# Edge loop of a graph layer in steps of twelve chunks, with members and the first type tile compared by tensor_scalar

## The chip, the cores and the metric

One core of a Trainium2 chip runs the kernel. The metric is the device time of one execution, in microseconds (us). Five engines work side by side, each with a queue of its own: TensorE (PE; its weight loads are PEld), VectorE (DVE), ScalarE (ACT), GpSimd (POOL) and SyncE (SP, here only for DMA). They wait for each other through semaphores.

## The reference

A layer of a graph network on x of 12,500 nodes by 256. With h = relu(layernorm(x)), for each of 200,000 edges (sorted by dst):

```python
h_src = h_hc[src]
r_uv = r_hc[edge_type]                       # 500 relation rows
m = clifford_linear(h_src * r_uv, msg_w, msg_b)
gate = sigmoid(r_uv @ gate_w.T + gate_b)
norm = max(deg_src[src] * deg_dst[dst], 1.0) ** (-0.5)
h_agg = segment_sum(m * gate * norm, dst)
out = x + clifford_linear(h_hc + h_agg, upd_w, upd_b)
```

The linear map of the message doesn't depend on the edge. So the kernel sums h[src] * gated_rel[type] over the edges of a node first, and multiplies by one combined matrix afterwards.

## The kernel before, in words

Three stages follow one another. `prepare` counts the degrees, normalises the rows and stores the scaled rows of h (257 floats each) as `h_tab` in DRAM. `stage_4` is the edge loop. `stage_5` multiplies the sums by the matrix and stores. The change is in `stage_4`; `prepare` only has sizes adapted to it.

The edges are cut into 1,568 chunks of 128, one edge per partition. A step of the loop handles BODY = 8 chunks, in two groups (g) of GRP = 4, each of two pairs (q = 0 to 3); there are 196 steps. What happens to a chunk:

- **Gather (GpSimd, L813).** An indirect DMA fetches the 128 rows of `h_tab` that the chunk's `src` names into `hrow`. The indices are cast ahead by ScalarE (`indices`, L843). Before the gathers of a pair GpSimd waits for `low_ready` of the same pair of the step before (L822), because `hrow` has one set of 8 places. Nothing but the wait, a semaphore increment and the gathers stands in GpSimd's queue.
- **Type one-hots.** SP loads the types of a group, the same 512 half-precision numbers into every partition (`typ_b`, L788). The 500 types fill KT = 4 tiles of 128. Tiles 0 to 2 of `one` are compared by VectorE (`tensor_scalar` is_equal with `rel_id`, L982); tile 3 is made by ScalarE as relu(1 - |id - type|), an Abs (L865) and a Relu (L870).
- **Relation rows (TensorE, `relate`, L918).** For each chunk 4 tiles x 2 halves (high and low part of the table) = 8 matmuls of 258 columns gather the gated relation row of each edge into `ps_rel`, which has two buffers of two chunks. `relate` of a pair waits for `msg_ready` of the pair two before (L914).
- **Product (VectorE, `multiply`, L991).** hrow = ps_rel * hrow, for a pair at a time (514 elements); it waits for the gathered rows and for `relate`.
- **Split.** ScalarE rounds the product to float32r (`high`, L859), VectorE subtracts it from the product (`low`, L995, `rest`). Both read `hrow`.
- **Members (ScalarE).** `member` is the one-hot of the edge's node place within the 128-node window: Abs with a bias from `place` (L849, the address computed from the step) and Relu (L853).
- **Sum over nodes (TensorE, `add`, L933).** member times high and low: 2 matmuls per chunk, into `ps_sum` of the group.
- **Into the accumulator (VectorE, `add`, L1009).** Two scalar_tensor_tensor per group add `ps_sum` to the one or two node tiles of `acc` (masks split the window); the tile number is loaded into a register.

The order of the work is written out by hand, engine by engine, in each engine's `step`: TensorE does relate(0), add(2) of the step before, relate(1), add(3) of the step before, relate(2), add(0), relate(3), add(1). VectorE and ScalarE weave their parts for the next step between those of this one. The loops run two steps to an iteration. If a flag says that a group of edges spans more than a window, a `general` path runs instead; it doesn't here.

## Time and profile before

| what | value |
|---|---|
| median of three runs | 2644.46 us (2644.32 to 2644.64) |
| the profiled execution | 2641.88 us |
| its span, first to last instruction | 2640.2 us |
| mean granted TensorE clock | 0.98 |
| busy: PE, PEld | 2359.2 us (89%), 2213.0 (84%) |
| busy: DVE, ACT, POOL | 2125.5 (81%), 2023.7 (77%), 1841.9 (70%) |
| gathers, first start to last start | 340.8 to 2511.6 us |
| last stage | 2522 to 2640.2 us |

The span is the time between the first and the last instruction of one profiled execution; the execution's own time is 1.7 us more. Busy shares are averages over the three stages. A group of instructions has its count, its busy time and the duration of one, and then the time that its engine stood idle just before its instructions, with what ended it. "issue" is idle time for which the profile shows no releaser. In a timeline, a row with x2 covers two instructions that follow each other. The records of two instructions of one engine can overlap by some tens of nanoseconds, so an engine's cadence is read from starts.

### The profile page before, as it was taken

The numbers are of one execution on the slowest core, as the hardware profiler recorded it, in microseconds if no ns is written. First come the engines' busy times: TensorE is split into PE (matmuls) and PEld (weight loads), VectorE is DVE, ScalarE is ACT, GpSimd is POOL, SyncE is SP. The second block draws the span as 40 slices with busy tenths as digits, with TensorE's granted clock in tenths as the row PEclk, the third lists the DMA queues.
The fourth block names the chain that finished last, engine by engine and source line by source line (L and its number), as shares of the span: only waits on it lengthen the run. The fifth ranks groups of instructions, "written<-read, shape, count | busy, mean of one in ns | idle before, by whom it ended". The sixth has DMA issues, their size and how long they took to land. (4 is left out here: it accounts for less than half of the span.)

```text
span 2640.2 us, 66043 instructions
## 1 busy us (share of the span) xinstructions
PE 2359.2 (89%) x18581; PEld 2213.0 (84%) x18581; DVE 2125.5 (81%) x4032; ACT 2023.7 (77%) x5015; POOL 1841.9 (70%) x1726
## 2 busy tenths in 40 slices
PE   5799679999999999999999989899999989999999
PEld 4687478888888888888888888888888888888877
DVE  8987668888888888888888888888888788788877
ACT  5845668888888888888888878788888878788855
POOL 6422577777777777777777777777777777777712
PEclk8699889999999999999999999999999999999999
DMA  9012644444444444444444444444444444444466
GB/s 280 21 56 92 218 115 119 118 120 119 118 119 118 119 119 119 120 118 122 120 120 118 118 115 120 119 119 119 119 121 117 118 115 120 118 118 119 116 192 212
DMA packets 196298, 328.70 MB, mean 125 GB/s; under 512 B 35689, under 2 KB 142581, under 8 KB 196273
## 3 DMA queue, kind: packets, MB, share of 16 engines
q0 software_dynamic: 78864, 219.23, 31.3%
q1 hardware_dynamic: 108813, 101.65, 13.9%
q10 hardware_dynamic: 8596, 7.52, 0.9%
q8 instruction: 12, 0.20, 0.0%
q14 instruction: 13, 0.11, 0.0%
HBM read 287.72 MB, written 40.55 MB: 124 GB/s over the span
## 5 line engine op out<-in xcount | busy, mean ns | idle before, releaser
L813 POOL DMA_INDIRECT hrow<-h_tab,idx x1568 | 1665.7, 1062 | 508.3 <-issue 449.1
L918 PE MATMUL ps_rel<-table,one 128*128 128x258 f32 x12544 | 1646.8, 284 | 34.5 <-ACT one L870 34.4
L918 PEld LDWEIGHTS ps_rel<-table,one 128*128 128x128 f32 x12544 | 1564.1, 190 | 50.5 <-issue 50.5
L991 DVE TENSOR_TENSOR hrow<-ps_rel,hrow 128x514 f32<-128x514 f32 x784 | 539.2, 688 | 409.5 <-DMA hrow<-h_tab,idx 394.5
L859 ACT CAST high<-hrow 128x514 fp32r<-128x514 f32 x784 | 488.4, 623 | 393.3 <-DVE hrow L991 392.6
L933 PE MATMUL ps_sum<-high,member 128*128 128x258 f32 x1568 | 436.5, 299 | 189.8 <-DVE low L995 188.8
L982 DVE TENSOR_SCALAR one<-typ_b,rel_id 128x512 fp32r<-128x512 f16 x1176 | 538.9, 485 | 3.5 <-DMA typ_b<-typ_row 3.5
L849 ACT ACTIVATE member<-iota,place 128x128 fp32r<-128x128 f32 x1568 | 537.7, 390 | 0.0
L995 DVE TENSOR_TENSOR low<-hrow,high 128x514 fp32r<-128x514 f32 x784 | 536.7, 685 | 0.1
L933 PEld LDWEIGHTS ps_sum<-high,member 128*128 128x128 f32 x1568 | 297.2, 190 | 246.7 <-issue 246.0
L933 PE MATMUL ps_sum<-low,member 128*128 128x258 f32 x1568 | 410.0, 282 | 0.0
L853 ACT ACTIVATE member<-member 128x256 fp32r<-128x256 f32 x784 | 327.8, 418 | 24.8
L1009 DVE SCALAR_TENSOR_TENSOR acc<-ps_sum,mask,acc 128x258 f32 x784 | 341.3, 475 | 0.7 <-issue 0.5
L933 PEld LDWEIGHTS ps_sum<-low,member 128*128 128x128 f32 x1568 | 295.6, 189 | 0.0
L865 ACT ACTIVATE one<-typ_b,rel_id 128x512 fp32r<-128x512 f16 x392 | 277.6, 708 | 2.8 <-DMA typ_b<-typ_row 2.8
L870 ACT ACTIVATE one<-one 128x512 fp32r<-128x512 f32 x392 | 245.0, 625 | 0.0
L485 POOL TENSOR_TENSOR work<-work,acc 128x512 f32<-128x512 f32 x49 | 62.6, 1278 | 153.6 <-ACT work L407 153.6
L606 DVE TENSOR_TENSOR one_lo<-ps_iota,src_lo 128x2048 bf16<-128x2048 bf16 x98 | 119.1, 1215 | 19.4 <-PE ps_deg L513 19.3
L513 PE MATMUL ps_deg<-one_hi,one_lo 128*128 128x98 bf16 x1568 | 96.7, 224 | 21.8 <-DVE one_hi L610 21.8
L513 PEld LDWEIGHTS ps_deg<-one_hi,one_lo 128*128 128x128 bf16 x1568 | 88.4, 107 | 28.8 <-DVE one_hi L610 27.8
L549 PE MATMUL turn<-upd_k,work 128*128 128x256 f32 x392 | 110.8, 405 | 0.0
L407 ACT COPY work<-turn 128x512 f32<-128x512 f32 x49 | 28.7, 585 | 98.7 <-PE turn L549 93.8
(126 smaller groups left out, 1146.1 us busy)
## 6 DMA issues: line engine op xcount, KB each, us to landing
typ_b<-typ_row SPq DMA_DIRECT2D x392, 128.0 KB, 3.1
hrow<-h_tab,idx POOLq DMA_INDIRECT x1568
base_out<-work SPq DMA_DIRECT2D x49, 256.0 KB, 2.2
acc<-in_x SPq DMA_DIRECT2D x6, 1792.0 KB, 14.9
h_tab<-acc SPq DMA_DIRECT2D x9, 899.5 KB, 5.4
row<-base_out SPq DMA_DIRECT2D x14, 512.0 KB, 4.1
out<-done_row POOLq DMA_DIRECT2D x14, 512.0 KB, 4.7
row<-base_out SPq DMA_DIRECT2D x14, 384.0 KB, 3.6
```

The lines of the kernel that those rows point to most:

```text
L813: nc.gpsimd.indirect_dma_start(rows, None, dram[table], bass.IndirectOffsetOnAxis(ap=index, axis=0)).then_inc(landed, 16)
L849: nc.scalar.activation(member[:, c, :], t["iota"][:, :], ACT.Abs, bias=t["place"][:, ds(i * BODY + c, 1)], scale=-1.0).then_inc(distance, 1)
L853: nc.scalar.activation(pair, pair.bitcast(F32), ACT.Relu, bias=1.0, scale=-1.0)
L859: nc.scalar.copy(high[:, places(q), 0:z.DX], hrow[:, 2 * q:2 * q + 2, :]).then_inc(high_ready[q], 1)
L865: nc.scalar.activation(one[:, g, z.KT - 1, :], typ_b[:, g, :], ACT.Abs, bias=t["rel_id"][:, z.KT - 1:z.KT], scale=-1.0).then_inc(typ_off[g ...
L870: nc.scalar.activation(one[:, g, z.KT - 1, :], one[:, g, z.KT - 1, :].bitcast(F32), ACT.Relu, bias=1.0, scale=-1.0).then_inc(one_last[g], 1)
L918: mm = nc.tensor.matmul(ps_rel[q % 2][:, c, 0:z.DM], one[:, g, k, ((q % 2) * 2 + c) * P:((q % 2) * 2 + c + 1) * P], t["table"][:, k, a, :] ...
L933: mm = nc.tensor.matmul(ps_sum[g][:, 0:z.DM], member[:, 2 * q + c, :], half[:, 2 * q + c, :], start=(q % 2 == 0 and c == 0 and a == 0), st ...
L982: last = nc.vector.tensor_scalar(one[:, g, k, :], typ_b[:, g, :], t["rel_id"][:, k:k + 1], None, ALU.is_equal)
L991: nc.vector.tensor_tensor(rows, ps_rel[q % 2][:, :, 0:z.DX], rows, ALU.mult).then_inc(msg_ready[q], 1)
L995: nc.vector.tensor_tensor(low[:, places(q), 0:z.DX], hrow[:, 2 * q:2 * q + 2, :], high[:, places(q), 0:z.DX].bitcast(F32), ALU.subtract).t ...
L1009: nc.vector.scalar_tensor_tensor(out=nodes, in0=ps_sum[g][:, 0:z.DM], scalar=t["mask"][:, n, ds(2 * i + g, 1)], in1=nodes, op0=ALU.mult, o ...
```

## The change

A step handles 12 chunks (GRP = 6), in four trios (TRI = 3) instead of four pairs, so there are 131 steps; in the last one only the trios that hold edges are worked: 130 x 4 + 1 = 521 trios, 1,563 chunks.

- `hrow` has two sets, for even and odd steps; GpSimd waits for the multiply of two steps before (`msg_ready`) instead of `low_ready` of the step before. Indices are cast two steps ahead.
- The product stays in PSUM: `multiply` writes into `ps_rel` (two buffers of three banks); the split and the subtraction read it there, and `relate` waits for `low_ready` of the trio two before instead of `msg_ready`.
- Members move from ScalarE to VectorE: one `tensor_scalar` is_equal per chunk, on an f16 iota kept as 5 rows of 26 (28 apart), into two sets of 130 columns, of which matmuls read 128.
- Type tile 0 stays on VectorE, one `tensor_scalar` of 768 elements per group, on `typ_b` kept as 3 rows of 256 (258 apart). Tiles 1 to 3 are all made by ScalarE: three Abs of 768 elements and one Relu over all three.
- The additions into `acc` are still two per group, now 6 chunks. The flat list of sources in `prepare` keeps its 1,568 columns under the name FLAT.

```diff
@@ -32,10 +32,12 @@
...
-GRP = 4
-BODY = 8
+GRP = 6
+BODY = 12
...
+ROWS = 5
+ROW = 26
...
-        self.PER = self.CH // self.NT
+        self.FLAT = self.NT * COUNT
...
                 nc.gpsimd.memset(t["eps"][:, :], EPS).then_inc(consts_set, 1)
-                nc.gpsimd.iota(t["iota"][:, :], [[1, P]], base=0, channel_multiplier=0,
+                nc.gpsimd.iota(t["iota"][:, :, 0:ROW], [[ROW, ROWS], [1, ROW]], base=0, channel_multiplier=0,
...
-        PAIRS = BODY // 2
+        TRI = 3
+        QS = BODY // TRI
         L = z.STEPS - 1
-        hrow = sb("hrow", [P, BODY, z.DX], F32)
+        TAIL = -(-(-(-z.E // P) - L * BODY) // TRI)
+        hrow = sb("hrow", [P, 2, BODY, z.DX], F32)
...
-        member = sb("member", [P, BODY, WIN], F32R)
-        typ_b = sb("typ_b", [P, 2, GRP * P], F16)
+        member = sb("member", [P, 2, BODY, ROWS * ROW], F32R)
+        typ_b = sb("typ_b", [P, 2, TRI, 2 * P + 2], F16)
...
-        ps_rel = [ctx.enter_context(nc.psum_tensor(f"ps_rel{n}", [P, 2, 512], F32)) for n in range(2)]
+        ps_rel = [ctx.enter_context(nc.psum_tensor(f"ps_rel{n}", [P, TRI, 512], F32)) for n in range(2)]
...
+        HALF = (z.STEPS - 2) // 2
         def over_steps(eng, step):
-            step(0, 0, True, False)
-            with eng.Fori(0, (L - 1) // 2) as j:
-                step(2 * j + 1, 1, False, False)
-                step(2 * j + 2, 0, False, False)
-            step(L, L % 2, False, True)
+            for n in range(2):
+                step(n, n, n // 2)
+            with eng.Fori(1, HALF) as j:
+                for n in range(2):
+                    step(2 * j + n, n, j)
+            for n in range(2 * HALF, z.STEPS):
+                step(n, n % 2, n // 2)
...
         def with_step(q, i):
-            return q % PAIRS, i + 1 + q // PAIRS
+            return q % QS, i + 1 + q // QS
...
-                    at_least(sp, one_ready[g], i)
+                    at_least(sp, one_first[g], i)
...
-                    at_least(sp, one_last[g], i)
+                    at_least(sp, type_off[g], i)
...
-                    sp.dma_start(typ_b[:, g, :], dram["typ_row"][ds(i * (BODY * P) + g * GRP * P, GRP * P)].rearrange(
-                        "(a n) -> a n", a=1).to_broadcast((P, GRP * P))).then_inc(typ_in[g], 16)
+                    sp.dma_start(typ_b[:, g, :, 0:2 * P], dram["typ_row"][ds(i * (BODY * P) + g * GRP * P, GRP * P)].rearrange(
+                        "(a r n) -> a r n", a=1, r=TRI).to_broadcast((P, TRI, 2 * P))).then_inc(typ_in[g], 16)
...
-                    def step(i, odd, first, last):
-                        for k in range(BODY):
-                            if k % GRP == 0:
-                                pool.wait_ge(idx_ready[k // GRP], i + 1)
-                            if k % 2 == 0:
-                                at_least(pool, low_ready[k // 2], i)
-                                hold(pool, passed[0])
-                            gather(hrow[:, k, :], "h_tab", idx[:, odd, k // GRP, k % GRP:k % GRP + 1], h_in[k // 2])
+                    def step(i, odd, before):
+                        for q in range(live(i)):
+                            if q % 2 == 0:
+                                pool.wait_ge(idx_ready[q // 2], i + 1)
+                            at_least(pool, msg_ready[q], i - 1)
+                            hold(pool, passed[0])
+                            for k in range(TRI * q, TRI * q + TRI):
+                                gather(hrow[:, odd, k, :], "h_tab", idx[:, odd, k // GRP, k % GRP:k % GRP + 1], h_in[odd][q])
                     over_steps(pool, step)
...
-                    def indices(i, odd, g):
-                        for q in range(2 * g, 2 * g + 2):
-                            at_least(act, h_in[q], 32 * (i - 1))
+                    def indices(i, g):
+                        odd = i % 2 if isinstance(i, int) else g_odd[0]
                         nc.scalar.copy(idx[:, odd, g, :], t["src16"][:, ds(i * BODY + g * GRP, GRP)]).then_inc(idx_ready[g], 1)
...
-                    def members(i, q):
-                        at_least(act, summed[q], i)
-                        for c in (2 * q, 2 * q + 1):
-                            nc.scalar.activation(member[:, c, :], t["iota"][:, :], ACT.Abs,
-                                                 bias=t["place"][:, ds(i * BODY + c, 1)], scale=-1.0).then_inc(distance, 1)
-                        pair = member[:, 2 * q:2 * q + 2, :]
-                        act.wait_ge(distance, (i * PAIRS + q) * 2 + 2)
-                        nc.scalar.activation(pair, pair.bitcast(F32), ACT.Relu, bias=1.0, scale=-1.0)
+                    g_odd = [0]
                     def split(i, q):
                         at_least(act, summed[q], i)
                         act.wait_ge(msg_ready[q], i + 1)
-                        nc.scalar.copy(high[:, places(q), 0:z.DX], hrow[:, 2 * q:2 * q + 2, :]).then_inc(high_ready[q], 1)
...
+                        nc.scalar.copy(high[:, places(q), 0:z.DX], ps_rel[q % 2][:, :, 0:z.DX]).then_inc(high_ready[q], 1)
+                    def distances(i, g):
                         act.wait_ge(typ_in[g], 16 * i + 16)
                         at_least(act, rel_ready[2 * g + 1], i)
-                        nc.scalar.activation(one[:, g, z.KT - 1, :], typ_b[:, g, :], ACT.Abs,
-                                             bias=t["rel_id"][:, z.KT - 1:z.KT], scale=-1.0).then_inc(typ_off[g], 1)
-                    def last_onehots(i, g):
-                        act.wait_ge(typ_off[g], i + 1)
-                        nc.scalar.activation(one[:, g, z.KT - 1, :], one[:, g, z.KT - 1, :].bitcast(F32), ACT.Relu,
-                                             bias=1.0, scale=-1.0).then_inc(one_last[g], 1)
-                    def step(i, odd, first, last):
-                        if not last:
-                            indices(i + 1, 1 - odd, 0)
-                            indices(i + 1, 1 - odd, 1)
+                        for k in range(1, z.KT):
+                            last = nc.scalar.activation(one[:, g, k, :].rearrange("p (r n) -> p r n", r=TRI), typ_b[:, g, :, 0:2 * P], ACT.Abs,
+                                                        bias=t["rel_id"][:, k:k + 1], scale=-1.0)
+                        last.then_inc(type_off[g], 1)
...
+                    def onehots(i, g):
+                        act.wait_ge(type_off[g], i + 1)
+                        part = one[:, g, 1:z.KT, :]
+                        nc.scalar.activation(part, part.bitcast(F32), ACT.Relu, bias=1.0, scale=-1.0).then_inc(one_ready[g], 1)
+                    def step(i, odd, before):
+                        g_odd[0] = odd
                         split(i, 0)
-                        last_onehots(i, 1)
-                        members(i, 1)
-                        split(i, 1)
...
-                            last_distances(i + 1, 0)
-                        split(i, 2)
-                        if not last:
-                            last_onehots(i + 1, 0)
-                        members(i, 3)
-                        split(i, 3)
-                        if not last:
-                            members(i + 1, 0)
...
+                        if exists(i, 2):
+                            onehots(i, 1)
+                        if exists(i, 1):
+                            split(i, 1)
+                        if exists(i + 2):
+                            indices(i + 2, 0)
+                        if exists(i + 1):
+                            distances(i + 1, 0)
+                        if exists(i, 2):
+                            split(i, 2)
+                        if exists(i + 1):
+                            onehots(i + 1, 0)
+                        if exists(i, 3):
+                            split(i, 3)
+                        if exists(i + 2, 2):
+                            indices(i + 2, 1)
+                        if exists(i + 1, 2):
+                            distances(i + 1, 1)
...
                         if q % 2 == 0:
+                            pe.wait_ge(one_first[g], i + 1)
                             pe.wait_ge(one_ready[g], i + 1)
-                            pe.wait_ge(one_last[g], i + 1)
                         r, n = with_step(q - 2, i)
-                        at_least(pe, msg_ready[r], n)
-                        for c in range(2):
+                        at_least(pe, low_ready[r], n)
+                        for c in range(TRI):
...
-                    def add(i, q):
+                    def add(i, q, odd):
                         g = q // 2
+                        if q % 2 == 0:
+                            pe.wait_ge(member_ready[g], i + 1)
+                            at_least(pe, added[g], 2 * i)
                         pe.wait_ge(high_ready[q], i + 1)
                         pe.wait_ge(low_ready[q], i + 1)
-                        if q % 2 == 0:
-                            at_least(pe, added[g], 2 * i)
-                        for c in range(2):
+                        final = q % 2 == 1 or not exists(i, q + 1)
...
+                    def step(i, odd, before):
+                        first = isinstance(i, int) and i == 0
+                        for q in range(QS):
+                            if exists(i, q):
+                                relate(i, q)
+                            if q < 2:
+                                if not first:
+                                    add(i - 1, q + 2, 1 - odd)
+                            elif exists(i, q - 2):
+                                add(i, q - 2, odd)
...
-                    def onehots(i, g, tiles):
-                        if tiles[0] == 0:
-                            dve.wait_ge(typ_in[g], 16 * i + 16)
-                            at_least(dve, rel_ready[2 * g + 1], i)
-                        for k in tiles:
-                            last = nc.vector.tensor_scalar(one[:, g, k, :], typ_b[:, g, :], t["rel_id"][:, k:k + 1], None,
-                                                           ALU.is_equal)
-                        if tiles[-1] == z.KT - 2:
-                            last.then_inc(one_ready[g], 1)
-                    def multiply(i, q):
-                        dve.wait_ge(h_in[q], 32 * i + 32)
+                    def first_types(i, g):
+                        dve.wait_ge(typ_in[g], 16 * i + 16)
+                        at_least(dve, rel_ready[2 * g + 1], i)
+                        nc.vector.tensor_scalar(one[:, g, 0, :].rearrange("p (r n) -> p r n", r=TRI), typ_b[:, g, :, 0:2 * P],
+                                                t["rel_id"][:, 0:1], None, ALU.is_equal).then_inc(one_first[g], 1)
+                    def members(i, g, odd):
+                        at_least(dve, summed[2 * g + 1], i - 1)
+                        for k in range(g * GRP, (g + 1) * GRP):
+                            last = nc.vector.tensor_scalar(member[:, odd, k, :].rearrange("p (r n) -> p r n", r=ROWS), t["iota"][:, :, 0:ROW],
+                                                           t["place"][:, ds(i * BODY + k, 1)], None, ALU.is_equal)
+                        last.then_inc(member_ready[g], 1)
+                    def multiply(i, q, odd, before):
+                        dve.wait_ge(h_in[odd][q], 16 * TRI * before + 16 * TRI)
                         dve.wait_ge(rel_ready[q], i + 1)
-                        rows = hrow[:, 2 * q:2 * q + 2, :]
-                        nc.vector.tensor_tensor(rows, ps_rel[q % 2][:, :, 0:z.DX], rows, ALU.mult).then_inc(msg_ready[q], 1)
+                        product = ps_rel[q % 2][:, :, 0:z.DX]
+                        nc.vector.tensor_tensor(product, product, hrow[:, odd, places(q), :], ALU.mult).then_inc(msg_ready[q], 1)
                     def rest(i, q):
                         dve.wait_ge(high_ready[q], i + 1)
-                        nc.vector.tensor_tensor(low[:, places(q), 0:z.DX], hrow[:, 2 * q:2 * q + 2, :],
+                        nc.vector.tensor_tensor(low[:, places(q), 0:z.DX], ps_rel[q % 2][:, :, 0:z.DX],
                                                 high[:, places(q), 0:z.DX].bitcast(F32), ALU.subtract).then_inc(low_ready[q], 1)
...
+                    def step(i, odd, before):
+                        first = isinstance(i, int) and i == 0
+                        for q in range(QS):
+                            if exists(i, q):
+                                multiply(i, q, odd, before)
+                            if q % 2 == 0 and not first:
+                                add(i - 1, q // 2)
+                            if q % 2 == 1 and exists(i + 1, q - 1):
+                                first_types(i + 1, q // 2)
+                            if exists(i, q):
+                                rest(i, q)
+                            if q % 2 == 0 and exists(i + 1, q):
+                                members(i + 1, q // 2, 1 - odd)
+                    for g in range(2):
+                        first_types(0, g)
+                        members(0, g, 0)
...
-        sb(keep, "iota", [P, P], F32)
+        sb(keep, "iota", [P, ROWS, ROW + 2], F16)
```

## Rows read from the trace of the kernel before

**Rows 1.** By line: count | busy us, mean ns | idle before; then L813: min/median/max.

```profile
L813 POOL DMA_INDIRECT hrow<-h_tab,idx x1568 | 1665.7, 1062 | 508.3 <-issue 449.1 <-DVE low L995 56.9 <-ACT idx L843 2.3
L991 DVE TENSOR_TENSOR hrow<-ps_rel,hrow 128x514 f32<-128x514 f32 x784 | 539.2, 688 | 409.5 <-DMA hrow<-h_tab,idx 394.5 <-PE ps_rel L918 10.3
...
L813 POOL DMA_INDIRECT hrow<-h_tab,idx x1568: 940/947/1595, 340.8 to 2511.6; - x196
```

**Rows 2.** Timeline of VectorE and GpSimd (start us, duration us), 1003 to 1026 us.

```profile
1003.65 0.87 DVE L982 TENSOR_SCALAR one<-typ_b,rel_id 128x512 fp32r<-128x512 f16 x2
...
1004.12 1.23 POOL L813 DMA_INDIRECT hrow<-h_tab,idx  x1 [0.30 <-issue]
...
1005.53 0.69 DVE L991 TENSOR_TENSOR hrow<-ps_rel,hrow 128x514 f32<-128x514 f32 x1 [1.00 <-DMA hrow<-h_tab,idx]
...
1005.64 0.95 POOL L813 DMA_INDIRECT hrow<-h_tab,idx  x1 [0.30 <-issue]
...
1006.76 0.68 DVE L995 TENSOR_TENSOR low<-hrow,high 128x514 fp32r<-128x514 f32 x1
...
1006.89 1.36 POOL L813 DMA_INDIRECT hrow<-h_tab,idx  x1 [0.30 <-issue]
...
1025.21 0.95 POOL L813 DMA_INDIRECT hrow<-h_tab,idx  x1 [0.57 <-issue]
```

**Rows 3.** Line L982 (min/median/max), then groups by line of VectorE and ScalarE.

```profile
L982 DVE TENSOR_SCALAR one<-typ_b,rel_id x1176: 466/478/723, 342.8 to 2507.5; 128x512 fp32r<-128x512 f16 x196
...
L995 DVE TENSOR_TENSOR low<-hrow,high 128x514 fp32r<-128x514 f32 x784 | 536.7, 685 | 0.1
...
L688 DVE TENSOR_TENSOR one_lo<-dst,one_hi 128x1568 f32<-128x1568 int16 x1 | 1.8, 1791 | 0.0
...
L849 ACT ACTIVATE member<-iota,place 128x128 fp32r<-128x128 f32 x1568 | 537.7, 390 | 0.0
...
L402 ACT COPY work<-turn 128x512 f32<-128x512 f32 x49 | 29.0, 591 | 0.9 <-PE turn L538 0.9
```

**Rows 4.** Timeline of ScalarE, VectorE and TensorE, 1049 to 1053 us.

```profile
1049.01 0.28 PE L933 MATMUL ps_sum<-high,member 128*128 128x258 f32 x1
...
1049.44 0.71 ACT L865 ACTIVATE one<-typ_b,rel_id 128x512 fp32r<-128x512 f16 x1
...
1050.06 0.63 ACT L859 CAST high<-hrow 128x514 fp32r<-128x514 f32 x1
...
1050.28 0.68 DVE L995 TENSOR_TENSOR low<-hrow,high 128x514 fp32r<-128x514 f32 x1
...
1050.59 0.62 ACT L870 ACTIVATE one<-one 128x512 fp32r<-128x512 f32 x1
...
1050.88 0.87 DVE L1009 SCALAR_TENSOR_TENSOR acc<-ps_sum,mask,acc 128x258 f32 x2
...
1051.41 0.28 PE L933 MATMUL ps_sum<-high,member 128*128 128x258 f32 x1
...
1051.68 0.69 DVE L991 TENSOR_TENSOR hrow<-ps_rel,hrow 128x514 f32<-128x514 f32 x1
...
1052.46 0.62 ACT L859 CAST high<-hrow 128x514 fp32r<-128x514 f32 x1 [0.21 <-DVE hrow L991]
```

**Rows 5.** Timeline of the edge loop's first and last microseconds.

```profile
342.77 2.07 DVE L982 TENSOR_SCALAR one<-typ_b,rel_id 128x512 fp32r<-128x512 f16 x5 [3.47 <-DMA typ_b<-typ_row]
...
348.19 0.69 DVE L991 TENSOR_TENSOR hrow<-ps_rel,hrow 128x514 f32<-128x514 f32 x1 [3.35 <-PE ps_rel L918]
...
2517.47 1.52 DVE L995 TENSOR_TENSOR low<-hrow,high 128x514 fp32r<-128x514 f32 x2
2517.64 0.62 ACT L859 CAST high<-hrow 128x514 fp32r<-128x514 f32 x1 [1.74 <-DVE hrow L991]
...
2520.61 0.88 DVE L1009 SCALAR_TENSOR_TENSOR acc<-ps_sum,mask,acc 128x258 f32 x2 [0.22 <-DVE acc L1009]
```

**Rows 6.** Line L666 of the first stage: duration min/median/max.

```profile
L666 DVE TENSOR_SCALAR acc<-acc x9: 1226/1228/2140, 249.5 to 288.0; 128x1792 f32<-128x1792 f32 x9
```

138 lines of the change are left out of this document (54 added, 84 removed).

## Prediction

> **What bounds the kernel now.** I read the groups of instructions by line first, because the edge loop is most of the span. In [rows 1] the indirect gathers of GpSimd (L813) are 1,568, one for each chunk of 128 edges; they run from 340.8 to 2511.6 us. They are busy for 1665.7 us and idle for 508.3 us, and 449.1 us of that idle time is "issue": the 0.30 us that GpSimd needs ahead of every gather. 1665.7 and 508.3 make 2174.0 us, which is the whole loop. So GpSimd never rests there, though its busy share looks low. The other side of it stands in the row of the multiply (L991): 394.5 of its 409.5 idle us end with the landing of a gathered row.
>
> Next I read the duration of one gather. The median is 947 ns, the longest 1595, the mean 1062 [rows 1]. The timeline shows what stretches one [rows 2]. The gather at 1004.12 starts under a pair of type comparisons (L982, 1003.65 to 1004.52) and takes 1.23 us. The one at 1006.89 starts under a `low` subtraction (L995, 1006.76 to 1007.44) and takes 1.36. The one at 1005.64 starts under a multiply (L991) and takes 0.95. L982 handles 512 elements in 478 ns, L995 514 in 685 [rows 3]: L982 runs at twice the rate. L995 has both its inputs in SBUF. L991 has one in PSUM and delays nobody. So two kinds of VectorE work hold up a gather that starts under them: the comparison at the fast rate, and the subtraction of two SBUF operands. Their price is (1062 - 947) ns x 1568 = 180 us.
>
> TensorE is the next resource: 20 matmuls, two chunks, lie between 1049.01 and 1051.41 [rows 4], so 1.20 us per chunk against GpSimd's 2174 / 1568 = 1.386.
>
> **The change, part by part.** I count a pair of trios (6 chunks); there are 521 trios, 1,563 chunks.
>
> *Gathers.* They write two sets of rows and wait for the multiply of two steps ago instead of `low`, so they can run 24 chunks ahead and nothing but their own pace holds them. The subtraction and the split now read the product from PSUM, so the two-SBUF-input case is gone. The type comparison reads 3 rows of 256 with gaps and writes one run of 768; `member` reads 5 rows of 26 and writes 130. I take both at the slow rate, hence without hold-up; the case against that is the first rival. GpSimd: 1563 x 0.947 = 1480, 1562 x 0.30 = 469, and 0.27 us more at each of 63 loop ends (the gather at 1025.21 waits 0.57 instead of 0.30 [rows 2]) = 17; together 1966 us, or 7.55 per pair.
>
> *TensorE.* The same ten matmuls per chunk: 7.2 us per pair. What is new is that `relate` waits for `low` of the trio two before, because the product lives in its PSUM buffer until then; its matmuls and the sums queued behind it wait with it.
>
> *VectorE.* The slow slope is (1791 - 685) / (1568 - 514) = 1.05 ns per element [rows 3]. Starts, not durations, fill an engine: L995 to L1009 is 0.60 us at 514 elements, so 0.87 for 771, and the multiply likewise; L1009 is 0.40 at 258, so it has a fixed part of 0.13 [rows 4]. A comparison of 768 is then 0.13 + 0.80 = 0.93, a member of 130 0.13 + 0.135 = 0.265. No row shows a member comparison: its bounds are 0.21 (the fixed part and half the elements) and 0.40 (the whole cadence of L1009, the only VectorE instruction of the loop with a computed address). I take 0.265, as L1009 with fewer elements is the nearest row. Per pair: two multiplies and two subtractions 3.5, one comparison 0.93, six members 1.59, one pair of L1009 0.80: 6.8 us, with room.
>
> *ScalarE.* It gives up the members, two Abs (390 ns each) and a Relu, and takes tiles 1 to 3 of the types. Abs goes from 390 ns at 128 elements to 710 at 512, 0.83 ns per element, and L865 to L859 is 0.62 [rows 3, 4], so an Abs of 768 is 0.83; the split (L859 to L870) is 0.53 at 514, so 0.10 of it is fixed, and the Relu over 2,304 elements is 0.10 + 1.91 = 2.01. The split is 0.53, plus 0.21 for 257 elements more, less 0.03 for reading PSUM (591 ns for 512 elements in L402 against 0.62 for L870): 0.71. Copies of six indices are 0.10. Per pair: 1.42 + 2.49 + 2.01 + 0.10 = 6.0 us, less than all others.
>
> *The ring across the two.* No engine's sum is the bound; the order is. Per pair ScalarE does split (odd), indices, three Abs, split (even), Relu; VectorE does multiply (even), L1009, subtract (even), six members, multiply (odd), comparison, subtract (odd). From one odd split to the next: split 0.71, indices 0.10, three Abs 2.49, the even split to the start of the subtraction 0.84 (a record of 0.80, and 0.04 to hand over, as from 2518.26 to 2518.30 [rows 5]), subtraction 0.87, six members 1.59, multiply 0.96 and 0.09 to hand over (1052.37 to 1052.46 [rows 4]) 1.05. The sum is 7.65 us per pair, just above GpSimd's 7.55 and TensorE's 7.2. With 24 matmuls (2.9 us), 0.4 to the multiply, and then split and subtraction, a PSUM buffer turns round in some 6.3 us of the 7.65, so the new wait for `low` stays covered; it would show if the pair fell under 7.2.
>
> *Ends.* Now the first multiply starts at 348.2, after type rows that land at 342.8 [rows 5]. Of those 5.4 us 1.4 are one Abs and a short Relu. Afterwards three Abs and the long Relu take 4.7 in their place, and eight more matmuls 1.0: 342.8 + 4.7 + 4.0 + 1.0 = 352.5, taken as 353. GpSimd's head start covers this. After the last multiply come 1.05, 0.84, 0.96 and the 2.5 us that the last sums and L1009 take now (2518.99 to 2521.49 [rows 5]): 5.35. Type loads become 261 of three 512-byte pieces each on SP's queue instead of 392; they are asked for a step ahead and are hidden; cover gone, each would cost a landing of about 3 us. What is before the loop and the last stage stay.
>
> **Sum.** 353 + 260 x 7.65 + 5.35 = 2347.4 against 2521.5 now: 174.1 us less. The profiled execution took 2641.9 us (span 2640.2); the median of the runs is 2644.5, 0.1% above. 2644.5 - 174.1 = 2470.4, **2470 us**. Of the 174, all but the 7 us of five fewer chunks is the hold-up of the gathers gone, cut short because the ring, not GpSimd, is now last.
>
> Reading PSUM instead of SBUF costs the subtraction nothing in this sum: L991 with its PSUM operand takes 688 ns, L995 from SBUF 685 [rows 1, 3]. The Trainium skill, "VectorE: DVE Perf Modes", section on the TRN2 errata, gives PSUM sources 62 cycles more of fixed time; at its 0.96 GHz that would be an estimated 0.065 us on the ring per pair and some 17 us on the total. The rows here differ from it, and I go by them.
>
> **Rivals.** *(A) The comparisons keep the fast rate.* L666 reads and writes 7 rows of 256 and takes 1226 ns for 1792 elements [rows 6], where the slow slope alone gives 1882. So an odd number of rows does not by itself end the fast rate. If the three or five rows of the output are counted like those of the input, the change does not do what its name says. A comparison is then 0.67 (two of three rows, 0.54, and 0.13), a member 0.21. The ring shrinks, but gathers are still held up: 180 us came with 538.9 + 536.7 = 1076 us of L982 and L995, 0.167 per us; 261 x 0.75 + 1563 x 0.30 = 665 us of fast records bring 111 us. GpSimd is last at 1966 + 111, and the time is 2440 (see B) + 111 = 2551. Against it: here the rows of the output touch, so that input (3 broken rows) and output (one run) differ, in L666 they do not. The Trainium skill, the same page, section "Mode 2×_2P", lets the fast mode in where the outermost dimensions are even, or odd and equal; L666 agrees with the second half, and no row shows odd against even.
>
> *(B) GpSimd still sets the pace,* because hand-overs overlap or members are nearer 0.21 (ring 7.3). The first gather stays at 340.8, 1966 us later the last has ended, 4.3 us after its end comes the last multiply (now from 2511.6 + 0.95 [rows 1] to 2516.9, 0.6 ahead of the subtraction at 2517.47 [rows 5]), then 5.35: 2316.5, 205 us less, 2440 us.
>
> *(C) Slower.* If L1009's 0.40 is what an instruction with a computed address takes to be issued, whatever its size, then six members take 2.4 us, the ring is 8.46 and the time 353 + 260 x 8.46 + 5.35 = 2558, 36 more than now: 2681 us. The point where it turns is a ring of 8.32, a member of 0.38. For it: twelve such instructions in a row, none of the kind now. Against: L849 on ScalarE also has a computed address, and its whole record is 0.39 us [rows 3].
>
> **How the numbers follow.** The forecast 0.58 (its own range 2445 to 2520, a member between 0.24 and 0.30), A 0.18, B 0.14, C 0.07, and 0.03 for what I don't see. The range goes from 2430 (B with every gather at its shortest, 940 ns) to 2585, which takes in A with a third more hold-up; left out are C and the far part of A and of the ring. A measurement of this kernel can tell about 0.2% (5 us) from no change. Faster 0.91, within it 0.02, slower 0.07.
>
> **What would show it.** Right: gathers with a mean near 0.95 us whatever VectorE does; a comparison record near 1.01 us and a member near 0.35; GpSimd waiting for the multiply now and then; 15.3 us per step; after an odd split three Abs back to back, and the even multiply's product waiting for them. Wrong: comparisons near 0.75 and stretched gathers (A); gathers back to back to the end and TensorE waiting for rows (B); members started each 0.4 us (C). TensorE waiting for `low` ahead of `relate` for long would break the step on the buffers.

## The result, and the profile after

| | before | after |
|---|---|---|
| median of the runs, us | 2644.39 (2642.38 to 2644.64, 4 runs) | 2445.49 (2443.78 to 2445.96, 4 runs) |
| span of the profiled execution, us | 2640.2 | 2442.1 |
| ratio to before | | 0.9248, 95% interval 0.9232 to 0.9264 |

The changed kernel is 198.9 us faster, where 174.1 was forecast (2445.5 against 2470). The gathers lost their hold-ups, and the ring of VectorE and ScalarE now sets the pace.

The page of the profile after, its part on busy time (us, share of the span, instructions):

```profile
PE 2316.0 (95%) x18531; PEld 2196.9 (90%) x18531; DVE 2202.0 (90%) x3895; ACT 1858.3 (76%) x2529; POOL 1653.7 (68%) x1721
```

Its groups of instructions by line: count, busy us, mean ns, then the engine's idle time before them and what ended it.

```profile
L824 POOL DMA_INDIRECT hrow<-h_tab,idx x1563 | 1478.1, 946 | 483.5 <-issue 464.2 <-ACT idx L854 19.4
...
L1004 DVE TENSOR_TENSOR ps_rel<-ps_rel,hrow 128x771 f32<-128x771 f32 x521 | 502.2, 964 | 16.5 <-PE ps_rel L926 6.3
L1008 DVE TENSOR_TENSOR low<-ps_rel,high 128x771 fp32r<-128x771 f32 x521 | 500.9, 961 | 118.9 <-ACT high L862 115.2
L996 DVE TENSOR_SCALAR member<-iota,place 128x130 fp32r<-128x130 f16 x1566 | 422.0, 339 | 0.0
...
L989 DVE TENSOR_SCALAR one<-typ_b,rel_id 128x768 fp32r<-128x768 f16 x261 | 261.8, 1003 | 3.8 <-DMA typ_b<-typ_row 3.8
```

Read the first row against the gathers of [rows 1]. The mean fell from 1062 to 946 ns, the median's own value. Busy time fell by 187.6 us and idle time by 24.8, so GpSimd's sum went from 2174.0 to 1961.6 us. The multiply (L1004 now) used to wait 394.5 us for landed rows. That is gone: it waits 16.5 us, and the subtraction waits 115.2 for ScalarE's `high`. The gathers' own line says how evenly they run (shortest, median, longest duration in ns):

```profile
L824 POOL DMA_INDIRECT hrow<-h_tab,idx x1563: 940/946/1206, 340.5 to 2298.9; - x196
```

One pair of trios in the timeline (start us, duration us):

```profile
1500.15 0.80 ACT L862 CAST high<-ps_rel 128x771 fp32r<-128x771 f32 x1 [1.46 <-DVE ps_rel L1004]
1500.85 0.20 ACT L854 CAST idx<-src 128x6 int32 x1
1500.94 2.59 ACT L869 ACTIVATE one<-typ_b,rel_id 128x768 fp32r<-128x768 f16 x3
...
1503.44 0.78 ACT L862 CAST high<-ps_rel 128x771 fp32r<-128x771 f32 x1
...
1504.25 0.96 DVE L1008 TENSOR_TENSOR low<-ps_rel,high 128x771 fp32r<-128x771 f32 x1 [0.46 <-ACT high L862]
...
1505.13 1.61 DVE L996 TENSOR_SCALAR member<-iota,place 128x130 fp32r<-128x130 f16 x6
...
1505.94 0.95 POOL L824 DMA_INDIRECT hrow<-h_tab,idx  x1 [0.30 <-issue]
...
1506.66 0.96 DVE L1004 TENSOR_TENSOR ps_rel<-ps_rel,hrow 128x771 f32<-128x771 f32 x1
...
1507.19 0.95 POOL L824 DMA_INDIRECT hrow<-h_tab,idx  x1 [0.30 <-issue]
...
1507.71 0.81 ACT L862 CAST high<-ps_rel 128x771 fp32r<-128x771 f32 x1 [1.46 <-DVE ps_rel L1004]
```

Follow the starts down: 0.70, 0.09, 2.50, 0.81, 0.88, 1.53 and 1.05 us, in all 7.56 from one odd split to the next. The two gathers are 1.25 us apart, so six take 7.50. The ring is last by 0.06 us. The loop's first multiply and its end:

```profile
352.52 0.97 DVE L1004 TENSOR_TENSOR ps_rel<-ps_rel,hrow 128x771 f32<-128x771 f32 x1 [4.78 <-PE ps_rel L926]
```

```profile
2318.94 0.97 DVE L1004 TENSOR_TENSOR ps_rel<-ps_rel,hrow 128x771 f32<-128x771 f32 x1 [1.00 <-PE ps_rel L926]
...
2323.04 0.88 DVE L1022 SCALAR_TENSOR_TENSOR acc<-ps_sum,mask,acc 128x258 f32 x2 [0.46 <-PE ps_sum L942]
```

(2318.94 - 352.52) / 260 = 7.56. The loop ends at 2323.9 where it ended at 2521.5 [rows 5]: 197.6 us earlier, nearly all of the 198.9.

### The profile page after: what moved, and what is told of

Same layout as the page of the kernel before. It is cut to its first block and busy times, and to the rows that moved or that the text cites. A ratio compares the mean times of both kernels' runs of the same rounds, so it can differ in the third digit from the quotient of the medians.

```text
span 2442.1 us, 57453 instructions
## 1 busy us (share of the span) xinstructions
PE 2316.0 (95%) x18531; PEld 2196.9 (90%) x18531; DVE 2202.0 (90%) x3895; ACT 1858.3 (76%) x2529; POOL 1653.7 (68%) x1721
## 5 line engine op out<-in xcount | busy, mean ns | idle before, releaser
L824 POOL DMA_INDIRECT hrow<-h_tab,idx x1563 | 1478.1, 946 | 483.5 <-issue 464.2
L862 ACT CAST high<-ps_rel 128x771 fp32r<-128x771 f32 x521 | 414.5, 796 | 386.4 <-DVE ps_rel L1004 386.4
L869 ACT ACTIVATE one<-typ_b,rel_id 128x768 fp32r<-128x768 f16 x783 | 676.3, 930 | 2.9 <-DMA typ_b<-typ_row 2.9
L1008 DVE TENSOR_TENSOR low<-ps_rel,high 128x771 fp32r<-128x771 f32 x521 | 500.9, 961 | 118.9 <-ACT high L862 115.2
L877 ACT ACTIVATE one<-one 128x2304 fp32r<-128x2304 f32 x261 | 556.5, 2132 | 0.0
L1004 DVE TENSOR_TENSOR ps_rel<-ps_rel,hrow 128x771 f32<-128x771 f32 x521 | 502.2, 964 | 16.5 <-PE ps_rel L926 6.3
L996 DVE TENSOR_SCALAR member<-iota,place 128x130 fp32r<-128x130 f16 x1566 | 422.0, 339 | 0.0
L989 DVE TENSOR_SCALAR one<-typ_b,rel_id 128x768 fp32r<-128x768 f16 x261 | 261.8, 1003 | 3.8 <-DMA typ_b<-typ_row 3.8
L1022 DVE SCALAR_TENSOR_TENSOR acc<-ps_sum,mask,acc 128x258 f32 x522 | 229.6, 481 | 0.5 <-PE ps_sum L942 0.5
L607 DVE TENSOR_TENSOR one_lo<-ps_iota,src_lo 128x2048 bf16<-128x2048 bf16 x98 | 119.1, 1215 | 19.5 <-PE ps_deg L514 19.4
L1208 PE MATMUL ps_final<-w_agg_back,a_tile 128*128 128x256 f32 x392 | 101.6, 383 | 0.0
```

The lines of the kernel that those rows point to most:

```text
L824: nc.gpsimd.indirect_dma_start(rows, None, dram[table], bass.IndirectOffsetOnAxis(ap=index, axis=0)).then_inc(landed, 16)
L862: nc.scalar.copy(high[:, places(q), 0:z.DX], ps_rel[q % 2][:, :, 0:z.DX]).then_inc(high_ready[q], 1)
L869: last = nc.scalar.activation(one[:, g, k, :].rearrange("p (r n) -> p r n", r=TRI), typ_b[:, g, :, 0:2 * P], ACT.Abs, bias=t["rel_id"][:, ...
L877: nc.scalar.activation(part, part.bitcast(F32), ACT.Relu, bias=1.0, scale=-1.0).then_inc(one_ready[g], 1)
L989: nc.vector.tensor_scalar(one[:, g, 0, :].rearrange("p (r n) -> p r n", r=TRI), typ_b[:, g, :, 0:2 * P], t["rel_id"][:, 0:1], None, ALU.is ...
L996: last = nc.vector.tensor_scalar(member[:, odd, k, :].rearrange("p (r n) -> p r n", r=ROWS), t["iota"][:, :, 0:ROW], t["place"][:, ds(i * ...
```

## The experiments

All times are medians of the kernel's own runs; the runs of the kernel before beside the experiments had medians of 2637 to 2640 us, up to 0.3% under the 2644.4 above, and the ratios in brackets are against those. "GpSimd's sum" is its gathers' busy time and the idle time ahead of them.

| kernel | time, us | mean gather, ns | GpSimd's sum, us | time - sum |
|---|---|---|---|---|
| before | 2644.4 | 1062 | 2174.0 | 470 |
| after | 2445.5 | 946 | 1961.6 | 484 |
| fast_cmp | 2449.4 | 963 | 1983.6 | 466 |
| members_fast | 2428.0 | 951 | 1964.2 | 464 |
| odd_equal | 2444.2 | 956 | 1973.0 | 471 |
| sbuf_rest | 2477.9 | 979 | 2008.0 | 470 |
| both_held | 2518.8 | 1010 | 2057.1 | 462 |
| held_two | 2621.1 | 1073 | 2154.5 | 467 |
| held_three | 2433.7 | 951 | 1965.3 | 468 |
| types_three | 2452.1 | 964 | 1984.9 | 467 |
| one_set | 2445.0 | 945 | 1972.2 | 473 |
| abs_early | 2426.7 | 948 | 1961.0 | 466 |
| early_members_fast | 2426.2 | 948 | 1959.7 | 466 |
| ring_plus | 2541.4 | 948 | 2056.8 | 485 |

Two patterns hold. Where VectorE waits for landed rows, the time is GpSimd's sum and some 462 to 470 us. Where the gathers end well before the loop (after, ring_plus), the rest is larger and the ring is last. (ring_plus has 571.8 us of "issue" where the other kernels in steps of twelve have 464 to 485, so waiting for the ring is in its sum under that name.) GpSimd's sum without hold-ups, 1961 and 466 us, is a floor of 2427 for this way of gathering.

### Is the ring last? (ring_plus, abs_early)

ring_plus issues one of the three Abs as three of one row each, so that the ring gets longer and nothing else changes:

```diff
-                            last = nc.scalar.activation(one[:, g, k, :]..., typ_b[:, g, :, 0:2 * P], ACT.Abs, ...)
+                            for r in range(TRI) if k == 1 else [slice(0, TRI)]:
+                                rr = slice(r, r + 1) if isinstance(r, int) else r
+                                last = nc.scalar.activation(one[:, g, k, :]...[:, rr, :], typ_b[:, g, rr, 0:2 * P], ACT.Abs, ...)
```

> The changed kernel with the Abs of tile 1 issued as three, one for each row of 256, which adds two fixed parts of about 0.19 us to the ring and no work. Theory R: 7.56 + 0.38 = 7.94 us per pair, 260 times 0.38 = 99 us more, about 2544 us. Rival G: ScalarE idles 1.46 us per pair and absorbs it, 2445 us.

abs_early takes one of the three Abs out of the ring: ScalarE does it while it waits for the odd multiply, ahead of the split instead of behind it.

```diff
+                        if exists(i + 1):
+                            distances(i + 1, 0, [1])
...
-                            distances(i + 1, 0)
+                            distances(i + 1, 0, [2, 3])
```

> The changed kernel with the first of the three Abs of a group moved ahead of the odd split, into ScalarE's idle 1.46 us after the Relu. Theory R (the ring of split, Abs, split, subtraction, members, multiply is last at 7.56 us per pair): the ring loses 0.83, GpSimd with 7.50 is last, last gather ends near 2294, about 2427 us. Rival G (GpSimd already sets the pace and the ring only follows): 2445 us, no change.

Measured: ring_plus 2541.35 us (ratio 0.9625, 0.9612 to 0.9638), abs_early 2426.70 us (0.9193, 0.918 to 0.9205). Splitting one Abs put 95.9 us on the total, 0.37 per pair; taking one out gave 18.8 back, until GpSimd was last. In abs_early's groups the multiply waits for landed rows again:

```profile
L824 POOL DMA_INDIRECT hrow<-h_tab,idx x1563 | 1482.5, 948 | 478.5 <-issue 474.3 <-ACT idx L854 4.1
...
L1010 DVE TENSOR_TENSOR ps_rel<-ps_rel,hrow 128x771 f32<-128x771 f32 x521 | 502.8, 965 | 95.8 <-DMA hrow<-h_tab,idx 84.8 <-PE ps_rel L932 7.4
```

So the ring bound the changed kernel, with GpSimd 19 us behind it. abs_early is faster than both kernels of the change.

### Do fast comparisons hold the gathers? (fast_cmp, members_fast, odd_equal)

fast_cmp takes the gaps out of both inputs, so that input and output are one run each:

```diff
-        typ_b = sb("typ_b", [P, 2, TRI, 2 * P + 2], F16)
+        typ_b = sb("typ_b", [P, 2, TRI, 2 * P], F16)
...
-        sb(keep, "iota", [P, ROWS, ROW + 2], F16)
+        sb(keep, "iota", [P, ROWS, ROW], F16)
```

> The changed kernel with the inputs of both comparisons kept without gaps (768 types and 130 numbers in one run), so that input and output have the same even shape. Theory H (comparisons at the fast rate hold gathers up): a comparison of 768 takes about 0.61 us and a member 0.28, the gathers are stretched to a mean of about 1.01 us, GpSimd becomes last with some 100 us more (261 x 0.61 + 1563 x 0.28 = 597 us of fast records at 0.167 us each), about 2526 us against 2445. Rival N (nothing is held up; the gain came from deeper prefetch and larger steps): the ring shortens by 6 x 0.05 us, GpSimd sets the pace with gathers of 0.95 us, about 2427 us.

Measured: 2449.35 us (0.928, 0.9262 to 0.9298), between the two. Its groups:

```profile
L824 POOL DMA_INDIRECT hrow<-h_tab,idx x1563 | 1505.4, 963 | 478.2 <-issue 475.3 <-ACT idx L854 2.9
...
L996 DVE TENSOR_SCALAR member<-iota,place 128x130 fp32r<-128x130 f16 x1566 | 347.2, 298 | 0.0
...
L989 DVE TENSOR_SCALAR one<-typ_b,rel_id 128x768 fp32r<-128x768 f16 x261 | 166.7, 639 | 3.7 <-DMA typ_b<-typ_row 3.7
```

The comparisons are fast (639 ns for 1003, 298 for 339), and the gathers are held: 1505.4 us for 1478.1. But 514 us of fast records cost 27 us, 0.05 per us, where the prediction's rival A had 0.167. Which of the two kinds holds them, members_fast asks: only the second line of the edit.

> As the changed kernel, but the member comparisons' input has no gaps, so that 9396 of them (six per six chunks, 1566 sixes) run at the fast rate of 298 ns where they take 339; the type comparison stays slow at 1003. Law by time (every us of fast comparison costs the gathers one sixth): 347 us of fast comparison engine time hold the gathers for some 58 us, GpSimd ends last, 2485 us. Law by kind (short comparisons hold nothing, only the long type comparison and the two-input subtraction do): gathers keep a mean near 946 ns, the ring loses 6 x 0.04 to 0.05 = 0.25 to 0.3 us of its 7.56, GpSimd becomes the last chain at 7.45, and the time is 2425 to 2430.

Measured: 2428.04 us (0.921, 0.9192 to 0.9228), as by kind. (The member comparisons are 1566 in all, not 9396 as I wrote above; the 347 us were right.)

```profile
L824 POOL DMA_INDIRECT hrow<-h_tab,idx x1563 | 1485.7, 951 | 478.5 <-issue 475.5 <-ACT idx L854 2.9
...
L996 DVE TENSOR_SCALAR member<-iota,place 128x130 fp32r<-128x130 f16 x1566 | 341.8, 299 | 0.0
```

For 342 us of short fast comparisons the gathers take 8 us more than in the changed kernel, and the shorter ring (six members take 1.26 us in its timeline where they took 1.61) hands the end to GpSimd. Both steps together (the first Abs early, fast members) should give nothing more:

> The first Abs ahead of the odd split, and the member comparisons' input without gaps as well. By the law by kind GpSimd is already the last chain with the early Abs alone (2426.7), so a shorter ring gives nothing more: 2425 to 2430. By the law by time the gathers are held for 58 us on top of it: about 2485.

Measured: 2426.16 us (0.9203, 0.9185 to 0.9221), the floor again. The same fast members are in it, and its gathers take 1481.5 us, only 3 more than in the changed kernel and 1 less than in abs_early (1482.5), which has none. So short fast comparisons cost the gathers next to nothing.

odd_equal leaves both gaps in the input and writes the type comparison to three rows with gaps of their own, so that input and output have the same three rows:

```diff
+        one0 = sb("one0", [P, 2, TRI, 2 * P + 2], F32R)
...
-                        nc.vector.tensor_scalar(one[:, g, 0, :].rearrange("p (r n) -> p r n", r=TRI), typ_b[:, g, :, 0:2 * P],
+                        nc.vector.tensor_scalar(one0[:, g, :, 0:2 * P], typ_b[:, g, :, 0:2 * P],
```

> The changed kernel with the output of the type comparison also kept as three rows of 256 with gaps, so that input and output are odd and equal. Reading R1 (odd and equal keeps the fast rate, as L666 did): its record falls from 1.00 us to about 0.75 (two of three rows), gathers that start under it are held up, 261 x 0.75 x 0.167 = 33 us on GpSimd's floor of 2427, about 2455 to 2460 us. Reading R2 (an odd number of rows is enough for the slow rate): 1.00 us, gathers at 0.95, 2445 us.

Measured: 2444.24 us (0.9259, 0.9245 to 0.9273).

```profile
L825 POOL DMA_INDIRECT hrow<-h_tab,idx x1563 | 1494.8, 956 | 478.2 <-issue 475.8 <-ACT idx L855 2.3
...
L991 DVE TENSOR_SCALAR one<-typ_b,rel_id 128x768 fp32r<-128x768 f16 x261 | 194.2, 744 | 4.1 <-DMA typ_b<-typ_row 4.1
```

The comparison is fast, 744 ns, and the gathers take 16.7 us more: R1 had the rate right, R2 the time. The time did not move: GpSimd's 1973.0 and 466 make 2439, still under the ring's 2445. The 16.7 us are no price of the comparison either. The ring's round is still 7.56 us, 0.06 more than six free gathers, and 260 times that is 16 us: the gathers lose just what they had to spare. One in six does it:

```profile
1500.68 0.74 DVE L991 TENSOR_SCALAR one<-typ_b,rel_id 128x768 fp32r<-128x768 f16 x1
...
1500.97 1.01 POOL L825 DMA_INDIRECT hrow<-h_tab,idx  x1 [0.30 <-issue]
```

The Trainium skill, "VectorE: DVE Perf Modes", section "Mode 2×_2P", admits an odd number of rows where both sides have the same; the rows agree from both sides, 744 ns with three and three, 1003 with three and one run.

### Does the subtraction with two SBUF inputs hold them? (sbuf_rest, both_held)

sbuf_rest writes the product back to `hrow`, as before, and split and subtraction read it there. The gathers then wait for `low` of two steps ago instead of the multiply.

```diff
-                            at_least(pool, msg_ready[q], i - 1)
+                            at_least(pool, low_ready[q], i - 1)
...
-                        nc.vector.tensor_tensor(product, product, hrow[:, odd, places(q), :], ALU.mult).then_inc(msg_ready[q], 1)
+                        nc.vector.tensor_tensor(rows, ps_rel[q % 2][:, :, 0:z.DX], rows, ALU.mult).then_inc(msg_ready[q], 1)
...
-                        nc.vector.tensor_tensor(low[:, places(q), 0:z.DX], ps_rel[q % 2][:, :, 0:z.DX],
+                        nc.vector.tensor_tensor(low[:, places(q), 0:z.DX], hrow[:, odd, places(q), :],
```

> The changed kernel with the product written to SBUF over the gathered rows and read from there by the split and the subtraction, so that the subtraction has two SBUF inputs again. Comparisons stay as changed. Theory H: gathers that start under the subtraction wait for its end; 521 x 0.96 = 500 us of it at 0.167 us each are 84 us or more (it lasts longer than before, so up to 165), GpSimd is last, 2510 to 2590 us, gathers with a mean of 1.00 to 1.05 us. Rival N: the same ring, about 2446 us.

Measured: 2477.90 us (0.9392, 0.9373 to 0.941): neither. Its timeline:

```profile
1503.89 0.84 ACT L863 CAST high<-hrow 128x771 fp32r<-128x771 f32 x1 [1.50 <-DVE hrow L1005]
...
1504.73 2.59 ACT L870 ACTIVATE one<-typ_b,rel_id 128x768 fp32r<-128x768 f16 x3
...
1504.76 0.96 DVE L1009 TENSOR_TENSOR low<-hrow,high 128x771 fp32r<-128x771 f32 x1
...
1505.41 1.14 POOL L824 DMA_INDIRECT hrow<-h_tab,idx  x1 [0.30 <-issue]
...
1507.22 0.82 ACT L863 CAST high<-hrow 128x771 fp32r<-128x771 f32 x1
...
1508.07 1.02 DVE L1009 TENSOR_TENSOR low<-hrow,high 128x771 fp32r<-128x771 f32 x1 [0.59 <-ACT high L863]
1508.10 0.95 POOL L824 DMA_INDIRECT hrow<-h_tab,idx  x1 [0.30 <-issue]
...
1509.01 1.61 DVE L997 TENSOR_SCALAR member<-iota,place 128x130 fp32r<-128x130 f16 x6
...
1510.55 0.94 DVE L1005 TENSOR_TENSOR hrow<-ps_rel,hrow 128x771 f32<-128x771 f32 x1
...
1511.59 0.84 ACT L863 CAST high<-hrow 128x771 fp32r<-128x771 f32 x1 [1.51 <-DVE hrow L1005]
```

Two things are to be seen. The ring grew: 0.84, 2.49, 0.85, 0.94, 1.54, 1.04 make 7.70 us, 0.13 to 0.14 more than in the changed kernel, in the splits and the subtractions on SBUF rows. Part of it is the gathers' doing: the subtraction at 1508.07, with a gather 0.03 us behind its start, takes 1.02 us, the one at 1504.76 takes 0.96. 260 of these are some 35 us, and 32.4 were measured. And one gather in six is held: it starts 0.65 us into a subtraction and takes 1.14 us. Yet VectorE never waits for rows there. Six gathers with one hold-up, 7.50 + 0.19, take just what the ring takes, and that is no accident: a gather that comes earlier against the subtraction is held longer, so the gathers fall in step with the ring. So the subtraction does hold gathers, but the hold-up only used up slack.

both_held puts both together (the edits of fast_cmp and of sbuf_rest).

> Both edits at once: comparisons without gaps and the subtraction on two SBUF inputs, in steps of twelve chunks. Theory H: both kinds of hold-up come back, 184 us or more on GpSimd's floor of about 2427: 2610 us or more, most of the gain gone. Rival N: the gain stays, at most 2445 us.

Measured: 2518.81 us (0.954, 0.9518 to 0.9562), again neither of the two. Its mean gather is 1010 ns, and VectorE waits 97.9 us for landed rows. 90.8 us more than members_fast go with 92.9 us more in GpSimd's sum. The fast members shorten the ring below the gathers, and from there on each hold-up counts.

### What is one hold-up worth? (types_three, held_three, held_two)

Before, three of the four type tiles were compared on VectorE. types_three gives it three tiles again, on type rows without gaps (the members stay at the slow rate; not all lines are shown):

```diff
+        ON_DVE = 3
...
-                        for k in range(1, z.KT):
+                        for k in range(ON_DVE, z.KT):
...
+                        for k in range(ON_DVE):
+                            last = nc.vector.tensor_scalar(one[:, g, k, :]..., typ_b[:, g, :, 0:2 * P], t["rel_id"][:, k:k + 1], ...)
```

> Type tiles 0 to 2 compared on VectorE from an input without gaps (three fast comparisons of 1566 tiles' worth each instead of one slow), ScalarE keeps the last. If it is the fast type comparisons that hold the gathers, each tile costs the 27 us that one tile cost: 3 x 27 on the GpSimd floor of 2427 is 2508 us, gather mean near 0.995. If one tile's 27 us was something else (an effect of the members), the gathers stay near 0.963 and the time is 2427 to 2455, unless VectorE's own work becomes the bound (it gains 2 x 0.32 us per six chunks on 6.8, 7.4: not above 7.56).

Measured: 2452.05 us (0.9301, 0.928 to 0.9323), with a mean gather of 964 ns: three times the fast type comparisons of fast_cmp, and no more hold-up. The 2508 us of additive hold-ups is out. VectorE's stretch from 600 to 2200 us is nearly full (busy us by engine; matmul records of 0.28 us start 0.12 us apart and overlap, so PE's number is no sign that TensorE is last; in held_three below it is seen waiting for `low`):

```profile
sum 1600.00, PE 1580.58 PEld 1537.04 DVE 1571.75 ACT 690.39 POOL 1215.31; mean PE 1580.58 PEld 1537.04 DVE 1571.75 ACT 690.39 POOL 1215.31
```

Its held gathers are of a kind that the others hardly have. They start some 0.3 us before the first of three fast comparisons, and still lose 0.1 us:

```profile
1504.03 1.05 POOL L825 DMA_INDIRECT hrow<-h_tab,idx  x1 [0.30 <-issue]
...
1504.35 1.67 DVE L991 TENSOR_SCALAR one<-typ_b,rel_id 128x768 fp32r<-128x768 f16 x3
```

held_three has all the holding operations of the kernel before, in steps of twelve: the edits of types_three, fast members, and the subtraction of sbuf_rest. The members stay on VectorE and the rows keep their two sets.

> The kernel before rebuilt in twelve-chunk steps: fast member comparisons, three fast type tiles on VectorE, and the subtraction with two SBUF inputs. If holds add, the 92 us of both_held over the GpSimd floor and the 54 us of two more type tiles give 2427 + 92 + 54 = 2573 us with a gather mean near 1.045. If the layout of the steps rather than these operations carried the gain, it stays near 2520.

Measured: 2433.72 us (0.9233, 0.9211 to 0.9254), far below both expectations. Everything that is supposed to hold gathers is in this kernel, and its gathers are nearly as free as those of the change (951 ns against 946). Every law that adds up hold-ups falls with it. One tile less on VectorE (`ON_DVE = 2`, nothing else) was the last experiment:

> As held_three, but VectorE compares type tiles 0 and 1 (ScalarE 2 and 3), so VectorE has one comparison of 0.61 us per six chunks less. If what a gather loses hangs on where its start falls against VectorE's operations: at three tiles VectorE's own work (98% busy, one round in 7.52 us) is a little longer than six free gathers (7.50), and the gathers settle where nothing holds them; at two tiles VectorE has 6.9 us of work, waits for the gathered rows (more than 50 us in all on the DMA), follows the gathers at a fixed distance as in both_held, and they are held again: gather mean 0.985 or more, time 2490 to 2550, so slower than held_three with less work on VectorE. If it was ScalarE's relief, or the number of comparisons, that set the times: gather mean 0.95 to 0.97 and 2434 to 2460.

Measured: 2621.07 us (0.9919, 0.9905 to 0.9934). One comparison of 0.62 us less for VectorE and 187 us more in all; the direction was expected, the size was not. both_held is the same kernel with one tile: 2519, 2621 and 2434 us with one, two and three. The groups of held_two, then of held_three:

```profile
L825 POOL DMA_INDIRECT hrow<-h_tab,idx x1563 | 1676.3, 1073 | 478.2 <-issue 475.9 <-ACT idx L855 2.3
...
L1008 DVE TENSOR_TENSOR hrow<-ps_rel,hrow 128x771 f32<-128x771 f32 x521 | 500.6, 961 | 347.1 <-DMA hrow<-h_tab,idx 336.2 <-PE ps_rel L928 4.2
```

```profile
L825 POOL DMA_INDIRECT hrow<-h_tab,idx x1563 | 1487.1, 951 | 478.2 <-issue 475.9 <-ACT idx L855 2.3
...
L1008 DVE TENSOR_TENSOR hrow<-ps_rel,hrow 128x771 f32<-128x771 f32 x521 | 494.3, 949 | 2.8 <-PE ps_rel L928 2.8
```

The timeline of held_two, VectorE and GpSimd:

```profile
1503.78 0.96 DVE L1012 TENSOR_TENSOR low<-hrow,high 128x771 fp32r<-128x771 f32 x1
...
1504.46 1.10 POOL L825 DMA_INDIRECT hrow<-h_tab,idx  x1 [0.30 <-issue]
...
1505.87 0.95 POOL L825 DMA_INDIRECT hrow<-h_tab,idx  x1 [0.31 <-issue]
...
1507.96 0.96 DVE L1012 TENSOR_TENSOR low<-hrow,high 128x771 fp32r<-128x771 f32 x1
...
1508.37 1.37 POOL L825 DMA_INDIRECT hrow<-h_tab,idx  x1 [0.31 <-issue]
```

And of held_three:

```profile
1502.69 1.00 DVE L1012 TENSOR_TENSOR low<-hrow,high 128x771 fp32r<-128x771 f32 x1
...
1502.70 0.95 POOL L825 DMA_INDIRECT hrow<-h_tab,idx  x1 [0.30 <-issue]
...
1503.74 2.96 PEld L928 LDWEIGHTS ps_rel<-table,one 128*128 128x128 f32 x24 [0.25 <-DVE low L1012]
...
1505.20 0.94 POOL L825 DMA_INDIRECT hrow<-h_tab,idx  x1 [0.30 <-issue]
...
1505.52 0.96 DVE L1012 TENSOR_TENSOR low<-hrow,high 128x771 fp32r<-128x771 f32 x1 [0.17 <-ACT high L864]
...
1508.49 1.81 DVE L992 TENSOR_SCALAR one<-typ_b,rel_id 128x768 fp32r<-128x768 f16 x3
...
1508.94 0.97 POOL L825 DMA_INDIRECT hrow<-h_tab,idx  x1 [0.30 <-issue]
```

Add start and duration. In held_two the gathers from 1504.46 and 1508.37 end at 1505.56 and 1509.74, each 0.82 us after the subtraction above them (ends 1504.74 and 1508.92). The gather of sbuf_rest ends 0.83 after its subtraction; the two stretched gathers of [rows 2] end 0.83 and 0.81 us after theirs (1004.52, 1007.44). So a held gather waits for the end of the operation that it meets, and then takes 0.82 us. Two cases differ. In odd_equal, above, the gather ends 0.56 us after the comparison of three rows. In types_three it ends 1.05 us after its start, about 0.12 behind the end of the first comparison (1504.35 and the mean record of 0.61). In held_three a gather starts 0.01 us after the subtraction or 0.32 before it, and loses nothing; one in six starts 0.45 us into the three comparisons, near the end of the first, and loses 0.02 or 0.03.

What a hold-up costs is therefore a matter of where gather starts fall. In held_two VectorE waits 336.2 us for rows, so its operations follow the gathers at a fixed distance, and that distance puts three starts in six under a holding operation. In held_three VectorE's own work fills its time (busy 1565.6 of 1600 us), and TensorE waits for its `low` (0.25 us at 1503.74). One round is 7.53 us, and six free gathers take 7.50.

The size of the hold-ups in the kernels where VectorE hardly or never waits for rows follows from that. Free gathers are faster than the round, so they run ahead until one of them meets a holding operation, and from there on it is held by just the difference:

| kernel | round, us (first to last multiply start, / 260) | 260 x (round - 7.50), us | gathers' busy time over 1478.1, us |
|---|---|---|---|
| odd_equal | (2319.7 - 353.3) / 260 = 7.56 | 16 | 16.7 |
| held_three | (2308.9 - 351.1) / 260 = 7.53 | 8 | 9.0 |
| types_three | (2327.8 - 350.6) / 260 = 7.60 | 27 | 28.4 |
| sbuf_rest | (2351.7 - 352.5) / 260 = 7.69 | 49 | 51.7 |

In these four the hold-ups are slack used up and cost no time; no run moves the gathers alone, so that the gathers settle by running ahead is a reading of the traces. In fast_cmp, both_held and held_two VectorE waits for rows, GpSimd sets the pace, and there hold-ups are paid for: over the floor of 2427 the three kernels take 22, 92 and 194 us, where their gathers are held for 27, 101 and 198. Why two tiles hold the gathers for 198 us and one tile for 101 is not predicted by anything here.

The Trainium skill, "SBUF — State Buffer", section "Who interferes with whom", describes an exclusive lock held for a whole instruction. The constant 0.82 us behind the end agrees with it, the 0.56 of odd_equal does not. The same section infers that a two-input VectorE operation on SBUF leaves descriptor generation alone, but also says that such an operation contends with a GpSimd instruction that reads SBUF. For these gathers the rows decide: the operation above the stretched ones of sbuf_rest and held_two is just that. An indirect gather reads its indices (`idx`) from SBUF; whether that is why it is held stays open, as no run issues plain DMAs from GpSimd in the loop.

### Do the gathers need 24 chunks of head start? (one_set)

One set of rows instead of two, so that GpSimd runs at most 12 chunks ahead and waits for the multiply of the step before:

```diff
-        hrow = sb("hrow", [P, 2, BODY, z.DX], F32)
+        hrow = sb("hrow", [P, 1, BODY, z.DX], F32)
...
-                            at_least(pool, msg_ready[q], i - 1)
+                            at_least(pool, msg_ready[q], i)
```

> The changed kernel with one set of gathered rows: GpSimd waits for the multiply of the step before, 12 chunks ahead instead of 24. Theory H: 12 chunks are 15 us, more than landing (4 us) and ring need, so the ring keeps the pace: 2445 us, within 5. Rival D (the depth of the prefetch brought the gain): GpSimd idles for the multiply, VectorE waits for landings, more than 2500 us.

Measured: 2445.01 us (0.9267, 0.9249 to 0.9285). GpSimd waits 6.7 us for the multiply (its idle time is 10.9 us more in all, 494.4 against 483.5), and nothing else moves. The second set of rows is worth nothing while the ring is last; in a kernel where GpSimd is last it was not tried.

## Why the prediction was right, and where it was off

The time came out at the lowest edge of the forecast's own range (2445 to 2520), nearer to rival B's 2440 than to 2470. So the number alone decides nothing; the starts, ring_plus and abs_early show that the ring was last, as forecast.

**What bound before.** Right. GpSimd's sum and 466 us give the time of every kernel in which VectorE waits for rows, the one before among them within 4 us.

**What held the gathers.** The two kinds were named rightly, and both go with the change: 1062 ns became 946. Of the 199 us, the hold-ups are 183 (187.6 less busy time, of which five gathers are 4.7). The idle time ahead of gathers gave 25 more, 56.9 of it the wait for `low` that is gone, against more "issue" (464.2 for 449.1) and 19.4 for indices. Some 19 went back because the ring ends later than GpSimd's floor: 183 + 5 + 25 - 19 = 194, and 5 are not traced. What no run shows is that the parts of the change that end the hold-ups were needed for this gain: held_three keeps every holding operation in steps of twelve and is 12 us faster than the change, and the kernel before in its steps of eight was not tried without them.

**The price of a hold-up** failed as a law. Rival A's 0.167 us per us of holding operation, taken from before as a whole, gave 2551 for the comparisons at the fast rate. fast_cmp took 2449. Operations of 0.3 us hold next to nothing, and for longer ones the place and the slack decide: beyond the 1478.1 us of the changed kernel the gathers took 27 us in fast_cmp, 101 in both_held, 198 in held_two and 9 in held_three. The forecast was spared only because the change removed all of them; that it didn't need the law was luck.

**The comparisons at the slow rate.** Right: 1003 and 339 ns, where records near 1.01 and 0.35 us were expected.

**GpSimd 7.55 per pair.** It was 7.50. The 0.27 us at each loop end is hardly there any more: a free gather follows another by 1.25 us nearly throughout. The sum is still 1961.6 us where 1966 was said, because the mean idle time ahead of a gather is 0.309 us (483.5 / 1563), not 0.30.

**VectorE 6.8 us per pair.** By its starts it was 7.1 (7.56 less the wait of 0.46); the type comparison occupies 1.02 us, not 0.93. That is off the path.

**The ring 7.65.** The right mechanism with a term too large: 7.56. Split 0.70 for 0.71, indices 0.09 for 0.10, Abs 2.50 for 2.49, split to subtraction 0.81 for 0.84, six members 1.53 for 1.59 (0.255 each, not 0.265), subtraction 0.88 for 0.87, hand-over the same. 260 x 0.09 is 23 us, and this is the whole miss of 25 but for the ends.

**The ends.** The first multiply starts at 352.5 (353 was said); from the last multiply to the end it is 5.0 us (5.35).

**The buffers.** The wait for `low` ahead of `relate` stayed covered, as said; the multiply waits 6.3 us for TensorE in all. One sign did not show: no row of the changed kernel has GpSimd waiting for the multiply. At 0.06 us per pair it gains 16 us on the ring by the end, and it may run 24 chunks, some 30 us, ahead. Reading PSUM cost nothing to be seen: the subtraction takes 961 ns from PSUM, and from SBUF 961 in held_two and 988 in sbuf_rest, where gathers start just behind it.

**The rivals.** A did not occur in the changed kernel; odd_equal shows what it would have looked like, and that even then the time stays. B missed by 5 us, since ring and GpSimd are 0.06 us per pair apart. C's 0.40 us per member is not there (it is 0.255, and the members come six in a row, where the prediction says twelve).

## What to carry to other kernels

Where GpSimd issues gathers, add up their busy time and the idle time before them; if that is the loop, look for gathers that end a fixed time after a VectorE operation. Don't price such hold-ups by the time of the operations above them: one comparison more or less moved this kernel by 187 us. Ask first whether the engine that waits for the gathers is idle for them: if it isn't, the hold-ups you see are slack used up. Take the holding operations away, and look at the starts again after every shift of work between engines. Once they are gone, walk the ring from split to split by its starts: one instruction moved into a wait gave 19 us for nothing.

## What the runs showed of the hardware that was not expected

- A held gather ends 0.81 to 0.83 us after the VectorE operation that holds it, in the rows of three kernels, a pair of comparisons once and a subtraction otherwise; a free one takes 0.94 to 0.95. Behind a comparison of three rows (odd_equal) it is 0.56.
- Held gathers fall in step with a slower round: their busy time over that of free ones is 260 times the round less 7.50 us, within 3 us, in four kernels.
- It goes both ways: a subtraction of two SBUF operands takes 1.02 us where a gather starts 0.03 us behind its start, and 0.96 otherwise (sbuf_rest).
- A subtraction of two SBUF operands, 1.0 us long, holds an indirect gather like a comparison at the fast rate.
- With fast comparisons of 130 elements (298 to 300 ns records, 1566 of them) the gathers take 3 to 8 us more than in the changed kernel; fast type comparisons of 768 elements, 261 of them, bring 20 us more (fast_cmp against members_fast).
- More work on VectorE made the kernel faster: 2621 us with two fast type comparisons per six chunks, 2434 with three (2519 with one).
- The rate of a comparison of three rows depends on both sides: 639 ns where both are one run, 744 where both have gaps, 1003 where only the input has.
